# A shift folded into the third score product, with copied key rows, and the next batch's first work moved ahead

### Which function is being tuned?

```python
xn = _layernorm(x)                       # no scale, no bias
k = einsum('bsd,kd->bsk', xn, Wk)
q = einsum('bsd,qd->bsq', xn, Wq)
v = einsum('bsd,vd->bsv', xn, Wv)
ak = einsum('bsk,qk->bsq', k, Wa)
e = einsum('biq,bjq->bij', q, ak)        # 1024 x 1024 scores per batch
alpha = softmax(e, axis=-1)
out = einsum('bij,bjv->biv', alpha, einsum('bsv,wv->bsw', v, Wb))
...
# then: gated MLP g; x = x + out * silu(g); a second layer with a recurrent state,
# a 16-head attention and 8 experts, of the same x
```

### Which lines change?

The matrix G is made from `Wa Wk` less its last column, so that the last row of r is zero. (The features of each normalised token add up to zero, so the scores differ at most by what the softmax drops.) That free last row of `spl[:, 1]` takes the negated maxima, and the product of `x_one` with `spl[:, 1]` is the high-by-low product and the shift in one. `x_one` is a copy of `xt_hi` by DMA (two transfers of 128 rows per batch) whose last row is overwritten with ones by a third. Each score tile now takes three products; the row of ones times `shift`, and the two clears of `shift` by GpSimd, are gone. In batches 1 to 3 the first row of scores, its maximum and four of the eight value products are made at the end of the batch before, among the last side pieces; the other score rows are spread anew, and VectorE gates the MLP's second unit ahead of splitting the first.

```diff
--- before.py
+++ after.py
@@ -180,7 +180,7 @@
         s_nat = wk[:, 0:S]
         act32 = [wk[:, S + i * CH:S + (i + 1) * CH] for i in range(3)]
         uaug = wk[:, S + 3 * CH:S + 3 * CH + NT * (D + 1)].rearrange("p (t n) -> p t n", n=D + 1)
-        negrow, shift = spl[0:1, 2, :], spl[:, 2, :]
+        negrow, x_one = spl[P - 1:P, 1, :], spl[:, 2, :]
         vaug4 = vaug[:, 0:NT * HM * (HDM + 1)].rearrange("p (t h n) -> p t h n", t=NT, n=HDM + 1)
 
         prods = [wk[:, (2 + u) * CH % (4 * S):(2 + u) * CH % (4 * S) + CH] for u in range(NCH * KM)]
@@ -223,7 +223,7 @@
         u_mm, u_ok = sig("u_mm", 2), sig("u_ok", 2)
         max_mm, row_max = sig("max_mm", NT), sig("row_max", NT)
         maxT, neg_ok, negrow_in = sig("maxT"), sig("neg_ok"), sig("negrow_in", 16)
-        shift_zero = sig("shift_zero", 1, 1)
+        x_one_in = sig("x_one_in", 48)
         l1_mm, l1_act, hid_hi, hid_lo = sig("l1_mm", 16), sig("l1_act", 8), sig("hid_hi", 24), sig("hid_lo", 24)
         gated = sig("gated", 8)
         sc_mm, sc_exp = sig("sc_mm", 16), sig("sc_exp", 16)
@@ -314,6 +314,7 @@
             sp.wait_ge(setup_v, 1)
             for t in range(NT):
                 sp.dma_start(bexp_sb[E * t:E * (t + 1), D * t:D * (t + 1)], bexp).then_inc(bexp_in, 16)
+            sp.wait_ge(x_lo.sem, 2)
             sp.wait_ge(wide_ok, 1)
             wide = sp.value_load(iflag[0:1, 0:1], min_val=0, max_val=1)
 
@@ -327,10 +328,21 @@
                     at = W_BLOCKS[n_] * HID
                     sp.dma_start(wblk[:, n_ % 2, :], fw[:, at:at + HID]).then_inc(wblk_in[n_ % 2].sem, 16)
 
+            def key_rows(c):
+                sl = slice(c * CH, (c + 1) * CH)
+                return sp.dma_start(x_one[:, sl].bitcast(F32), xt_hi[:, sl].bitcast(F32))
+
+            def ones_in_last_row():
+                return sp.dma_start(x_one[P - 1:P, :].rearrange("p (a n) -> p a n", n=P).bitcast(F32),
+                                    one_row[0:1, :].bitcast(F32).unsqueeze(1).broadcast_to([1, S // P, P]))
+
+            for c in range(NCH):
+                up(x_one_in, key_rows(c), 16)
+            sp.wait_ge(x_one_in.sem, 32)
+            up(x_one_in, ones_in_last_row(), 16)
             for b in range(B):
                 with sp.If(wide > 0):
                     weight_blocks(b, 0, 2)
-                sp.wait_ge(shift_zero.sem, shift_zero.at(b, 0))
                 sp.wait_ge(neg_ok.sem, neg_ok.at(b, 1))
                 up(negrow_in, sp.dma_start(negrow[:, :].bitcast(F32), negT[:, :].bitcast(F32)), 16)
                 with sp.If(wide > 0):
@@ -359,12 +371,18 @@
                 sp.wait_ge(res_ok.sem, res_ok.at(b, 2))
                 if b < B - 1:
                     up(x_in, load_x(b + 1), 16)
+                    for c in range(NCH):
+                        sp.wait_ge(x_hi.sem, x_hi.at(b, 3 + c))
+                        up(x_one_in, key_rows(c), 16)
                 o = out[bass.ds(b, 1)].rearrange("o (t p) d -> p (o t) d", p=P)
                 for c in range(NCH):
                     if c and b == B - 1:
                         break
                     sp.wait_ge(fin_ok.sem, fin_ok.at(b, c + 1))
                     up(stored, sp.dma_start(o[:, c * TPC:(c + 1) * TPC, :], fin[:, c * TPC:(c + 1) * TPC, :]), 16)
+                    if c == 0 and b < B - 1:
+                        sp.wait_ge(x_one_in.sem, x_one_in.at(b + 1, 32))
+                        up(x_one_in, ones_in_last_row(), 16)
             sp.wait_ge(x_in.sem, x_in.at(B, 0))
             for h in range(2):
                 sp.wait_ge(end_fin, h + 1)
@@ -412,7 +430,9 @@
             so_far()
             done(v.tensor_tensor(decay[:, 2 * KM:3 * KM], decay[:, KM:2 * KM], cols_sb[:, COL["bv"]:COL["bv"] + KM], ALU.mult))
             v.wait_ge(setup_p, 1)
-            done(v.tensor_copy(xn[:, 5 * D:6 * D], ps[:, 0, 0:D]), "Wa Wk")
+            done(v.tensor_copy(mrow[:, :], ps[:, 0, D - 1:D]))
+            so_far()
+            done(v.tensor_scalar(xn[:, 5 * D:6 * D], ps[:, 0, 0:D], mrow[:, 0:1], None, ALU.subtract), "Wa Wk")
             v.wait_ge(setup_p, 2)
             done(v.tensor_copy(gh_hi[:, :], ps[:, 1, 0:2 * D]))
             so_far()
@@ -483,15 +503,18 @@
                     v.wait_ge(l1_act.sem, l1_act.at(b, n_ + 1))
                     h_ = act32[n_ % 3]
                     up(gated, v.scalar_tensor_tensor(h_, ps[:, L1_BANKS[c][m % 2] + 1, :], col("w2s", m), h_, ALU.mult, ALU.mult))
+
+                def gate_split(c, m):
+                    n_ = c * KM + m
                     v.wait_ge(gated.sem, gated.at(b, n_ + 1))
                     split_hidden(n_, 2 * c, m)
 
-                def row_maximum(t):
-                    v.wait_ge(max_mm.sem, max_mm.at(b, t + 1))
+                def row_maximum(t, of=b):
+                    v.wait_ge(max_mm.sem, max_mm.at(of, t + 1))
                     bank = MAX_BANKS[t % 2]
                     up(row_max, v.tensor_reduce(mx[:, t:t + 1], ps[:, bank:bank + 2, :], AX.XY, ALU.max))
 
-                for t in range(NT):
+                for t in range(NT) if b == 0 else range(1, NT):
                     row_maximum(t)
                     if b == 0 and t == 2:
                         v.wait_ge(setup_p, 4)
@@ -527,8 +550,14 @@
                     up(pv_norm, v.tensor_scalar(s_nat[:, t * D:(t + 1) * D], o[:, 0:D], mrow[:, 0:1], None, ALU.mult))
                     v.wait_ge(pv_norm.sem, pv_norm.at(b, t + 1))
 
-                for m in range(KM):
-                    gate_unit(0, m)
+                gate_unit(0, 0)
+                gate_unit(0, 1)
+                gate_split(0, 0)
+                gate_unit(0, 2)
+                gate_split(0, 1)
+                gate_unit(0, 3)
+                gate_split(0, 2)
+                gate_split(0, 3)
                 if b == 0:
                     norms, biases = qk_max[:, 0:2], cols_sb[:, COL["mbq"]:COL["mbq"] + 2]
                     v.wait_ge(lw_hi_ok, 1)
@@ -549,6 +578,7 @@
                 for m in range(KM):
                     divide(m)
                     gate_unit(1, m)
+                    gate_split(1, m)
                 act_units(0, 8, 1)
                 act_units(4, 12, 0)
                 act_units(8, 16, 2)
@@ -783,6 +813,8 @@
                             v.wait_ge(head_in.sem, head_in.at(b, 2))
                             softmax8_shift(w3d(6), 0, 1, hs_sub)
                     elif what == "nat":
+                        if i == 2 * NG - 1 and b < B - 1:
+                            row_maximum(0, b + 1)
                         attention_out(i)
                     elif what == "v":
                         value_copy(i)
@@ -881,7 +913,6 @@
         @block.gpsimd
         def _(g_):
             g_.memset(half, -0.5).then_inc(half_set, 1)
-            g_.memset(shift.bitcast(I32), 0).then_inc(shift_zero.sem, 1)
             g_.wait_ge(half_set, 1)
             g_.wait_ge(var1_ok.sem, 1)
             g_.tensor_tensor(rstd1, var1, half, ALU.pow).then_inc(rstd1_ok.sem, 1)
@@ -920,7 +951,6 @@
                     g_.wait_ge(s_.sem, s_.at(b, s_.per))
                 for c in range(NCH):
                     inverse_root(c, c + 3)
-                up(shift_zero, g_.memset(shift.bitcast(I32), 0))
                 g_.wait_ge(o_norm.sem, o_norm.at(b, 1))
                 up(o_scaled, g_.tensor_tensor(xnv, xnv, rows_sb[:, D:2 * D].unsqueeze(1).broadcast_to([P, NT, D]), ALU.mult))
                 g_.wait_ge(o_scaled.sem, o_scaled.at(b, 1))
@@ -1191,17 +1221,21 @@
                         ins = mm(ps[:, bank + c, :], spl[:, 0, t * P:(t + 1) * P], xT(c)[0], True, True)
                     ins.then_inc(max_mm.sem, 1)
 
+                def u_unit(t):
+                    ins = split3(ps[:, 4 + t // TPC, (t % TPC) * D:(t % TPC + 1) * D], *tok(t), gh_hi[:, D:2 * D], gh_lo[:, D:2 * D])
+                    if t % TPC == TPC - 1:
+                        up(u_mm, ins)
+
                 t_.wait_ge(r_hi.sem, r_hi.at(b, 0))
-                row_scores(0)
+                if b == 0:
+                    row_scores(0)
                 t_.wait_ge(oT_ok.sem, oT_ok.at(b, 0))
                 t_.wait_ge(r_lo.sem, r_lo.at(b, 0))
                 row_scores(1)
-                for t in range(NT):
-                    ins = split3(ps[:, 4 + t // TPC, (t % TPC) * D:(t % TPC + 1) * D], *tok(t), gh_hi[:, D:2 * D], gh_lo[:, D:2 * D])
-                    if t % TPC == TPC - 1:
-                        up(u_mm, ins)
-                    if t % 2 == 1 and b:
-                        row_scores(2 + t // 2)
+                for t in range(NT) if b == 0 else range(TPC, NT):
+                    u_unit(t)
+                    if b and t in (5, 7):
+                        row_scores(2 + (t - 5) // 2)
                 if b == 0:
                     t_.wait_ge(setup_v, marks["flags"])
                     mm(ps[:, 1, 0:1], ones, flags[:, 0:1], True, True).then_inc(setup_p, 1)
@@ -1268,15 +1302,21 @@
                 def score_products(n_):
```

(24 more changed lines are left out.)

### What does the profiler show before the change?

The page is one execution under the profiler, slowest core; times in us unless marked ns, Lnnn a source line. Parts: engine busy times, 40 slices in busy tenths (PEclk is TensorE's granted clock), DMA queues, the critical chain, the costliest instruction groups (busy, mean ns, idle before and its releaser), DMA issues.

```text
span 995.6 us, 20044 instructions
## 1 busy us (share of the span) xinstructions
PE 951.5 (96%) x8050; PEld 538.9 (54%) x8050; DVE 551.3 (55%) x1342; ACT 742.1 (75%) x915; POOL 195.1 (20%) x142
## 2 busy tenths in 40 slices
PE   4999999999899999999989999999999999999996
PEld 3788743334388863334458884333536887433342
DVE  6645734664555664565565574456457467446544
ACT  5443699998863379999965348999895436999986
POOL 1200302331410020332340002133142003023214
PEclk9999999999999999999999999999999999999998
DMA  6000133000000023200000012310000001320000
GB/s 252 1 1 1 18 49 57 12 2 3 1 22 1 1 34 50 53 2 2 2 22 1 1 12 39 50 36 1 3 1 23 1 1 18 49 47 2 2 2 24
DMA packets 17648, 22.31 MB, mean 22 GB/s; under 512 B 2992, under 2 KB 14352, under 8 KB 17296
## 3 DMA queue, kind: packets, MB, share of 16 engines
q1 hardware_dynamic: 17552, 20.99, 10.4%
HBM read 7.85 MB, written 2.10 MB: 10 GB/s over the span
## 4 chain that ended last, share of the span: by engine, by line
PE 76%; ACT 10%; DVE 7%; issue 6%; DMA 0%; POOL 0%; DVEq 0%; ACTq 0%; POOLq 0%
PE ps L1135 76%; ACT big L1086 6%; ACT spl L1039 1%; DVE wk L571 1%; DVE mx L492 1%; DVE st L280 1%; ACT xn L1058 1%; PE ps L1155 1%; DVE wk L717 1%; DVE wk L747 0%; DMA xnext<-in_x 0%; DVE spl L468 0%; ACT qz L1034 0%; DVE flags L428 0%; ACT spl L978 0%
## 5 line engine op out<-in xcount | busy, mean ns | idle before, releaser
L1086 ACT ACTIVATE big<-ps 128x1024 f32<-128x1024 f32 x512 | 490.8, 1034 | 32.8 <-PE ps L1135 32.3
L1135 PE MATMUL ps<-big,vaug 128*32 128x512 f32 x2048 | 272.7, 604 | 2.9 <-ACT big L1086 1.6
L1135 PE MATMUL ps<-hid 32*128 32x512 f32 x1024 | 130.4, 491 | 6.1 <-ACT big L1086 4.3
L1135 PE MATMUL ps<-hid,fw_sb 128*128 128x512 f32 x416 | 101.2, 397 | 0.3 <-DVE hid L476 0.3
L1002 ACT ACTIVATE wk<-ps,cols_sb 128x512 f32<-128x512 f32 x64 | 40.5, 687 | 80.2 <-PE ps L1135 74.4
L912 POOL TENSOR_TENSOR qz<-qz,wk 128x512 f32<-128x512 f32 x32 | 41.1, 1285 | 291.0 <-DVE wk L717 291.0
L1135 PEld LDWEIGHTS ps<-hid 32*128 32x128 f32 x1024 | 49.2, 181 | 77.5 <-issue 40.8
L1135 PEld LDWEIGHTS ps<-hid,fw_sb 128*128 128x128 f32 x416 | 77.5, 188 | 18.5 <-DVE hid L476 1.1
L898 POOL TENSOR_TENSOR st<-st 128x4 f32<-128x4 f32 x16 | 16.1, 1009 | 357.4 <-DVE st L560 288.0
L1135 PEld LDWEIGHTS ps<-big,vaug 128*32 128x32 f32 x2048 | 40.9, 108 | 68.7 <-issue 35.6
L735 DVE SCALAR_TENSOR_TENSOR big<-ps,sm,big 128x128 f32<-128x128 f32 x128 | 44.4, 347 | 59.1 <-PE ps L1135 53.1
(11 more groups left out here) (221 smaller groups left out, 1567.5 us busy)
## 6 DMA issues: line engine op xcount, KB each, us to landing
hid<-spl SPq DMA_DIRECT2D x288, 32.0 KB
xnext<-in_x SPq DMA_DIRECT2D x4, 512.0 KB, 4.2
big<-in_fw SPq DMA_DIRECT2D x1, 1877.0 KB, 10.1
out<-qz SPq DMA_DIRECT2D x7, 256.0 KB, 2.3
hid<-one_row SPq DMA_DIRECT2D x16, 96.0 KB
wk<-in_lw SPq DMA_DIRECT2D x1, 1476.0 KB, 15.2
big<-in_fw SPq DMA_DIRECT2D x1, 939.0 KB, 11.9
cst_sb<-in_cst SPq DMA_DIRECT2D x1, 440.0 KB, 4.4
```

The costliest lines, as they stand in the source:

```text
L1086: up(ms_exp, a.activation(prob[:, at:at + 2 * CH].rearrange("p (h n) -> p h n", n=CH), ps[:, bank:bank + 2, :], ACT.Exp, scale=HDM ** -0.5))
L1135: return t_.matmul(out_, lhsT, rhs, start=start, stop=stop, **kw)
```

### What were the times without the change?

| what | before |
|---|---|
| time, median of 3 runs | 998.73 us (998.31 to 998.92) |
| the profiled execution, its own time | 997.37 us |
| its span in the trace | 995.6 us |
| TensorE matmuls (PE), busy | 951.5 us, 96%, 8050 matmuls |
| TensorE weight loads (PEld), busy | 538.9 us, 54% |
| VectorE (DVE), busy | 551.3 us, 55% |
| ScalarE (ACT), busy | 742.1 us, 75% |
| GpSimd (POOL), busy | 195.1 us, 20% |
| granted TensorE clock, mean | 0.997 |

### What happened to the run time?

Faster: a run takes 1.7% less time than it did.

The changed kernel takes 981.55 us (median of 4 runs, 980.61 to 981.92) against 998.52 us (4 runs, 997.46 to 998.92) of the kernel before: 17.0 us less, ratio 0.9833 with a 95% interval of 0.982 to 0.9847. Of all runs behind this document one stands apart, 1262.5 us at a mean granted clock of 0.661 where the others have 0.991 or more, a run of the kernel with the value products late; it is left out of that kernel's time.

A forecast was written before the change was run, and what follows sets the result against it. The prediction took TensorE, busy 96% of the span, to bound the kernel. It summed 13.0 + 2.1 + 0.8 - 1.0 = 14.9 us, so 998.7 - 14.9 = 983.8 us, with a range of 981.5 to 988.0.

The forecast's parts named there:

- The fold: Score stage, from the transpose of the maxima on: 14 products of 0.23 us fewer per batch, 13.0 us in four batches.
- The new order of gating: VectorE's gating and splitting in the MLP: a short wait goes, 0.2 us per batch by estimate, 0.8 us in the sum.
- ScalarE keeps up: Exponentials in the score stage: 0.51 us each, with 0.33 us idle per tile, against a new tile of 0.69 us.
- The early first maximum: VectorE's chain, batches 1 to 3: one link of 1.15 us goes; counted 0.7 us per batch, 2.1 us in all.
- the early value products: With the early score products they fill idle TensorE time; what they relieve later is hidden by the maxima.
- The fold's two products ahead of the transpose: Two of sixteen saved products per batch, ahead of the maxima's transpose: VectorE decides there, so they were not counted.
- 1 us taken off for the row of maxima: The row of maxima must land about 0.5 us sooner; 1 us deducted for that and for small new waits.
- The strongest way to slower: Copies queue ahead of stores and shift row, arriving after the maxima; TensorE stands 5 us per batch, about 1004 us; slower 0.02.

### Why was the prediction right, and which terms were mis-sized?

The main cause of the 17.0 us is the fold of the shift into the third score product. A score tile (128 keys by 512 queries) took four 512-column products of TensorE, the fourth of a row of ones, to subtract each query's maximum; it now takes three. One product costs 0.23 us, and there are 64 tiles. 14 of the 16 products saved per batch lie behind the transpose of the maxima (where TensorE turns the row maxima that VectorE has made), and the stretch from there to the first use of the exponentials shrank from 15.50 to 12.24 us, 3.26 us in each of four batches, 13.0 us. With everything but the fold made, the kernel took 993.82 us, 4.0 us less than the kernel before, measured alongside it (997.82 us); the other 13.0 us came only with the fold. The forecast was 983.8 us, 14.9 us less, with a range of 981.5 to 988.0; the measured 981.55 us lies at the very edge of that range.

- **The fold is worth 14 x 0.23 us per batch, 13.0 us.** Right in size, but it needed a partner, the new order in which VectorE gates and splits the units of the MLP's first layer, and the forecast did not see that it did. That the change had this partner in it was luck for this term. With the fold alone the kernel took 988.21 us, 9.7 us less than before, and the stretch shrank by 2.30 us only. In the old order VectorE hands back a pair of TensorE's result buffers after every gate, cast and subtraction, 1.85 us. With the fold TensorE needed two of these after only six products each (1.4 us); with four products per score tile there had been seven and eight (1.6 and 1.8 us).
- **The new order of gating removes a wait of 0.2 us per batch, 0.8 us in all.** This step failed. Without the fold the order is worth 0.4 us, inside the noise (994.18 against 993.82 us), as the wait of 0.24 us was one of a weight load behind which no product came late. With the fold, taking it back costs 3.4 us (984.91 us), because it keeps new waits from arising. In the sum it adds nothing to the 13.0 us, which had counted the fold in full.
- **ScalarE keeps up.** Right, barely: sixteen exponentials ran gapless in 8.21 us, and one of TensorE's weight loads waited for them, 0.18 us, without delay to its products.
- **The early first maximum is worth 0.7 us per batch, the early value products nothing, 2.1 us in all.** Mis-sized: the stretch from the heads' output step to the transpose shrank by 1.36 us, 4.1 us in three batches. The first maximum's part is 0.98 us: with it late the kernel took 984.25 us, 2.7 us more. I had taken off about 0.45 us for the output step behind it; the next maximum started 1.39 us after TensorE's output step instead of 1.23, so the delay was 0.16 us. The fold's two products ahead of the transpose, which the sum put at nothing, took 0.13 us from this stretch with the fold alone (10.73 us) and 0.36 us with the early work in place (9.86 us without the fold, 9.50 with it). The part of the value products, with the score rows spread anew, is 0.27 us in this stretch and not measurable in time (981.31 us with them late), so that they only fill idle time was right within the noise.
- **1 us taken off for the row of maxima, which must land sooner, and for small waits.** It did not come: TensorE's first product with that row began at 517.23 us, 0.23 us after the product before it, with no idle time.
- **The strongest way to slower: the copies of the 128 key rows share one queue with the stores and arrive after the maxima, about 1004 us.** It did not happen. The two copies of key rows were issued at 495.81 us, over 20 us before their first use (517.23), and the row of ones at 510.53; no wait for them is marked.

Corrected, the sum is 13.0 + 4.1 = 17.1 us. The forecast was 14.9 us: 2.0 us too little at the border of the batches, 1.0 us taken off for nothing, 0.8 us added for nothing. The last error hid part of the other two: without it the forecast would have been 14.1 us.

On the price of a product the Trainium skill, "TensorE: Matmul & The Clock Gate", section "Back-to-back issue gap", gives for an isolated product the column count over 2.4 GHz plus 2.5 ns, an estimate of 0.216 us for 512 columns, and about 0.131 us for a product in a stream where each has its own weight load. The trace has 0.227 us (three products in 0.68 us), with a new weight tile for each: near the first figure and not the second. The measured distance is what the sum needs.

### What carries over to other kernels?

A product taken off a busy engine pays only where no other engine's chain ends later: count what lies behind the last such meeting point, and check the rhythm of every engine that hands buffers back, not only the one that consumes the result. Here a mere reordering, worth nothing before, was worth 3.4 us once the products were gone; such a reordering is to be tried together with the cut, and not judged alone. And where a chain of equal links on one engine decides (eight maxima of 1.15 us), a link moved to the batch before is worth nearly its whole length (0.98 us of 1.15), while work moved on the waiting engine is worth next to nothing (0.27 us of 1.3 in that stretch, and nothing measurable in the time).

### What did the runs show of the hardware?

In the profiled execution of the changed kernel TensorE's granted clock fell in the first batch, between the score rows and the MLP's first layer. The columns are those of the windows view: the stretch, its length, then busy time of PE, PEld, DVE, ACT and POOL, the granted clock, DMA share and GB/s.

```profile
28.00:32.00 4.00, 3.46 (x13) 2.43 (x12) 3.75 (x6) 0.15 (x1) 3.28 (x1) 1.00 0.34 131
32.00:34.00 2.00, 1.40 (x6) 0.89 (x6) 2.00 (x3) 0.00 (x0) 0.00 (x0) 1.00 0.01 2
34.00:36.00 2.00, 1.83 (x5) 1.47 (x6) 1.46 (x2) 0.41 (x1) 0.00 (x0) 0.57 0.00 0
36.00:38.00 2.00, 2.00 (x6) 1.57 (x6) 0.77 (x1) 1.58 (x3) 0.00 (x0) 0.57 0.00 0
```

The kernel before, in the same stretch:

```profile
32.00:34.00 2.00, 1.27 (x4) 0.78 (x5) 2.00 (x4) 0.00 (x0) 0.00 (x0) 1.00 0.00 0
34.00:36.00 2.00, 1.83 (x10) 1.46 (x9) 1.67 (x2) 0.70 (x1) 0.00 (x0) 1.00 0.00 0
```

And the kernel with the fold alone:

```profile
24.00:28.00 4.00, 4.00 (x20) 4.00 (x21) 0.24 (x3) 2.09 (x3) 2.99 (x2) 0.50 0.00 0
28.00:32.00 4.00, 3.77 (x13) 2.46 (x13) 3.78 (x5) 0.04 (x1) 3.60 (x1) 0.50 0.34 131
32.00:34.00 2.00, 1.65 (x6) 0.99 (x6) 2.00 (x2) 0.00 (x0) 0.00 (x0) 0.90 0.01 2
```

At a mean of 0.57 the clock was most of the time at the lower of its two levels, 1.2 GHz, and the products came every 0.43 us. The transpose of the first batch stood at 40.19 us; in the kernel with the value products late, whose clock stayed at 1.00 there, it stood at 38.91. That is most of why the profiled spans differ by 15.6 us and the sum of the stretches by 17.1 us. In whole runs it is not seen: another run of the changed kernel, at a mean granted clock of 0.998, took 981.82 us, the profiled one, at 0.995, 981.92 us.

One more experiment's profile has such a fall, the first maximum late (0.69 at 34 to 36 us, 0.50 at 36 to 38 us). The low stretch of the fold alone is another one, further ahead. A granted clock of 1.00 that the view gives before about 30 us does not mean full speed: in the changed kernel and in the one before, products of 128 columns came every 0.21 us from 24 to 27 us, as in the fold alone at 0.50, while the same products in batch 2 came every 0.11 us.

TensorE was busy 1.40 of 2 us ahead of the fall, but the kernel with the old order of gating was so too and had none, and the kernel before had 1.27 of 2 us and none. Both kernels with the fall at 34 us have the copies of 128 rows at 28 to 32 us (131 GB/s), but so have two kernels without a fall, and in the fold alone the clock was low before the copies; so what brings the fall is open. The Trainium skill, "TensorE: Matmul & The Clock Gate", section "What's actually happening", says that the gate follows how busy TensorE has been of late; these rows neither show nor refute that.
